# Another order of attention chunks, and an expert bias moved off the matmul engine

**Profile.** The page is one execution under the profiler, slowest core; times in us unless marked ns, Lnnn a source line. Parts: engine busy times, 40 slices in busy tenths (PEclk is TensorE's granted clock), DMA queues, the critical chain, the costliest instruction groups (busy, mean ns, idle before and its releaser), DMA issues.

```text
span 769.2 us, 14628 instructions
## 1 busy us (share of the span) xinstructions
PE 667.4 (87%) x5062; PEld 346.6 (45%) x5062; DVE 594.8 (77%) x1352; ACT 453.5 (59%) x922; POOL 206.9 (27%) x208
## 2 busy tenths in 40 slices
PE   4867889989898889999999999989868897998970
PEld 1522333332323434555444454433334466997960
DVE  6699989999999878878698698784224978787615
ACT  4400156757676666656768768787643643776741
POOL 7500230000000770032220310100000576466770
PEclk9955599999999999999999999989898996899995
DMA  5348443010111101023222220120033012344436
GB/s 146 86 119 137 131 91 90 1 49 12 56 47 60 29 11 37 29 61 67 57 43 70 46 55 18 23 59 3 1 120 101 26 49 66 52 62 58 55 34 165
DMA packets 59194, 46.53 MB, mean 60 GB/s; under 512 B 6305, under 2 KB 51617, under 8 KB 59121
## 3 DMA queue, kind: packets, MB, share of 16 engines
q1 hardware_dynamic: 48562, 36.32, 17.9%
q0 software_dynamic: 10560, 9.29, 8.3%
HBM read 27.96 MB, written 17.43 MB: 59 GB/s over the span
## 4 chain that ended last, share of the span: by engine, by line
PE 46%; DVE 29%; DMA 7%; issue 7%; POOL 5%; ACT 5%; ACTq 0%; SPq 0%; POOLq 0%; DVEq 0%
DVE part_max L1233 14%; PE bank L1710 13%; PE bank L1695 8%; PE bank L1676 7%; DMA acc_d<-arena,add_to 5%; PE bank L1699 2%; PE bank L1811 2%; POOL token_of L921 2%; PE bank L1680 2%; PE bank L1601 1%; ACT arena L1021 1%; PE bank L1591 1%; PE bank L1797 1%; PE bank L1635 1%; PE bank L1760 1%
## 5 line engine op out<-in xcount | busy, mean ns | idle before, releaser
L1021 ACT ACTIVATE arena<-bank 128x512 f32<-128x512 f32 (+3 forms) x640 | 299.3, 538 | 183.0 <-PE bank L1699 108.6
L1233 DVE TENSOR_REDUCE part_max<-bank 128x1 f32<-128x512 f32 (+3 forms) x640 | 350.0, 602 | 43.6 <-PE bank L1676 21.7
L1676 PE MATMUL bank<-k_stack,q_stack 60*128 60x512 bf16 (+3 forms) x640 | 188.0, 380 | 22.0 <-DVE part_max L1233 19.8
L1695 PE MATMUL bank<-q_stack,k_stack 60*128 60x512 bf16 (+3 forms) x640 | 172.8, 357 | 3.8 <-ACT arena L1021 3.4
L1710 PE MATMUL bank<-arena,v_aug 128*32 128x512 f32 (+3 forms) x1280 | 155.9, 560 | 4.8 <-ACT arena L1021 4.6
L1676 PEld LDWEIGHTS bank<-k_stack,q_stack 60*128 60x128 bf16 x640 | 50.1, 94 | 131.9 <-DVE part_max L1233 112.9
L1695 PEld LDWEIGHTS bank<-q_stack,k_stack 60*128 60x128 bf16 x640 | 50.3, 95 | 70.0 <-ACT arena L1021 57.3
L955 POOL DMA_INDIRECT acc_d<-arena,add_to x39 | 61.8, 1585 | 37.6 <-ACT arena L1098 30.1
L1680 PE MATMUL bank<-hide_q,ident_b 64*128 64x128 bf16 x512 | 71.5, 236 | 0.0
L935 POOL DMA_INDIRECT sums_d<-arena,token_of x16 | 25.3, 1584 | 170.6 <-DVE arena L1344 163.2
L1699 PE MATMUL bank<-hide_k,ident_b 64*128 64x128 bf16 x512 | 58.8, 221 | 0.0
(11 more groups left out here) (271 smaller groups left out, 766.1 us busy)
## 6 DMA issues: line engine op xcount, KB each, us to landing
arena<-in_fc_dram SPq DMA_DIRECT2D x32, 256.0 KB, 2.8
rows_d<-arena SPq DMA_DIRECT2D x3, 890.5 KB, 6.8
lay1b<-rows_d SPq DMA_DIRECT2D x13, 205.5 KB, 2.7
acc_d<-zeros SPq DMA_DIRECT2D x2, 1088.0 KB, 5.7
q_stack<-in_w_dram SPq DMA_DIRECT2D x1, 2048.0 KB, 9.0
arena<-acc_d SPq DMA_DIRECT2D x8, 256.0 KB, 4.8
q_stack<-q_d SPq DMA_DIRECT2D x32, 48.0 KB
q_stack<-max_part SPq DMA_DIRECT2D x96, 2.0 KB
```

The source lines that it names most:

```text
L1021: act.activation(probsT[:, n % NP, lo:QC], bank[2 + n % 3][:, lo:QC], ACT.Exp).then_inc(probsT_ready, 1)
L1233: dve.reduce_max(part_max[:, k % 3, j % 2 * (G // 2) + j // 2, a, kc:kc + 1], bank[MAX_BANKS[n % 3]][:, 0:w], AX.X).then_inc(max_read, 1)
L1676: mm = pe.matmul(bank[MAX_BANKS[n % 3]][:, 0:w], q_stack[rows, c, slot, P * a:P * (a + 1)], k_stack[rows, g, QC * kc:QC * kc + w], start=T ...
L1695: mm = pe.matmul(bank[2 + n % 3][:, lo:QC], k_stack[rows, g, P * kt:P * (kt + 1)], q_stack[rows, c, slot, lo:QC], start=True, stop=True)
```

**Old kernel.**

| what | value |
|---|---|
| time, median of 3 runs | 770.2 us (762.67 to 775.19) |
| profiled execution, time | 771.01 us |
| profiled execution, span | 769.2 us |
| PE busy | 667.4 us (87%) |
| DVE busy | 594.8 us (77%) |
| ACT busy | 453.5 us (59%) |
| POOL busy | 206.9 us (27%) |
| mean granted clock of PE, share of full speed | 0.909 |
| chain that ended last | PE 46%, DVE 29%, DMA 7%, issue 7% |

**Computes.**

```python
# first layer, attention: 16 heads, 4 groups of keys and values, causal, with a slope per head
scores = einsum('bhgqd,bhkd->bhgqk', qg, k) * scale
attn = softmax(scores + where(causal, slopes * rel, -inf))
s = einsum('bhgqk,bhkd->bhgqd', attn, v) ... @ Wo + bo
# first layer, experts: each of 16 experts takes its 128 best tokens
xe = xn[top_k(logits.T, 128)]
h = gelu(xe @ fc1.T + fc1_bias)
y = h @ fc2.T + fc2_bias
output = zeros.at[idx].add(y * gates); output = output / gate_sums
x = x + s * silu(output)
```

**Modification.** The last three groups are no longer taken one after the other: after the four chunks of group 0 come the three chunks of quarter 3, then those of quarters 2, 1 and 0, with the groups in alternating order. The finish of a quarter may start once the last chunk of that quarter has its output. The bias of the experts' outputs is laid out by the host as 128 equal rows, loaded into another tile (1 MB in place of 8 KB), multiplied by the gate on GpSimd, and added on VectorE in the operation that applies the gate to the product. The product with the row of ones is gone, and the scheduler's duration for `y_begun` is 0.55 in place of 0.95.

```diff
--- before.py
+++ after.py
@@ -60,7 +60,7 @@
              "take": ("scalar", 0.25, 0.28), "hidden": ("vector", 0.55, 0.69), "y": ("vector", 0.55, 0.5),
              "attnT": ("scalar", 0.9, 0.6), "s0": ("vector", 1.1, 0.69), "xn1": ("scalar", 0.9, 0.6)}
 MAX_PER_EXP, ROWS_LATER = 1.0, 12
-FIRST_HALF = {"hidden_begun": 0.55, "y_begun": 0.95}
+FIRST_HALF = {"hidden_begun": 0.55, "y_begun": 0.55}
 NEG_BIG = -1e38
 
 
@@ -203,7 +203,11 @@
 
 
 def schedule():
-    chunks = [(g, c) for g in range(KVH) for c in (range(NCH) if g % 2 == 0 else reversed(range(NCH)))]
+    chunks = [(0, c) for c in range(NCH)]
+    for c in reversed(range(NCH)):
+        rest = [(g, c) for g in range(1, KVH)]
+        chunks += rest if c % 2 else reversed(rest)
+    last_of = {c: k for k, (g, c) in enumerate(chunks)}
     max_units, first_max, quads = [], [0], []
     for k, (g, c) in enumerate(chunks):
         max_units += [(k, 2 * pair + half, a, kc) for pair in range(G // 2) for a in range(TPC) for kc in range(c + 1)
@@ -290,7 +294,7 @@
                 options.append((0.2, *topk[0]))
         elif experts and experts[0][0] in ("take", "hidden_begun", "hidden", "y_begun", "y"):
             options.append((SIDE_LATE, *experts[0]))
-        if finish and not experts and not topk and (finish[0][0] != "attnT" or at["turn_out"] >= n_chunks - finish[0][1]):
+        if finish and not experts and not topk and (finish[0][0] != "attnT" or at["turn_out"] > last_of[finish[0][1]]):
             options.append((SIDE_LATE, *finish[0]))
         options = [(urgency, t.earliest(kind, i), kind, i) for urgency, kind, i in options]
         soonest = min((start for _, start, _, _ in options), default=float("inf"))
@@ -380,7 +384,6 @@
         ident_b = sb("ident_b", [P, 2, P], BF16)
         hide_q = sb("hide_q", [P, 2, P], BF16)
         hide_k = sb("hide_k", [P, 2, P], BF16)
-        ones_row = sb("ones_row", [1, P])
         zeros = sb("zeros", [P, ACCW])
         bn = sb("bn", [P, TT, 6])
         mv = sb("mv", [P, TT, 2])
@@ -446,7 +449,6 @@
         positions_f, pos_f, pos_rest = (part(11776 + QC * i, QC)[0:NB] for i in range(3))
         x_route = part(14336, TT, D)
         unused_row = part(13320, ROW)
-        fc2b = xrow[0:1, :, :].rearrange("p a d -> p (a d)")[:, 0:E0 * D]
 
         probsT = part(0, NP, QC)
         out_tok = part(4096, TT, D)
@@ -463,6 +465,8 @@
         rest1 = lay1b[:, :]
         w1 = lay1[:, 0:4096].rearrange("p (e f) -> p e f", e=E1)
         w2 = lay1[:, 4096:8192].rearrange("p (e f) -> p e f", e=E1 * FT)
+        fc2b = rest1[:, 1024:1024 + E0 * D]
+        gated_bias = rest1[:, 3072:3072 + BATCH * D].rearrange("p (i d) -> p i d", d=D)
         ws1 = rest1[:, 0:512]
         ws2 = rest1[:, 512:1024].rearrange("p (e f) -> p e f", e=FT)
         PP = rest1[:, 1024:1024 + T + 1]
@@ -576,6 +580,7 @@
         fc1_in = [sem(f"fc1_in{i}") for i in range(2)]
         fc2_in = [sem(f"fc2_in{i}") for i in range(2)]
         fc2b_in = sem("fc2b_in")
+        gated_bias_ready = sem("gated_bias_ready")
         taken_in = [sem(f"taken_in{i}") for i in range(BATCH)]
         gelu0_ready = sem("gelu0_ready")
         scattered = sem("scattered")
@@ -755,8 +760,7 @@
                         sp.dma_start(ws1, ws1_d).then_inc(shared_in, 16)
                         sp.dma_start(ws2, ws2_d.rearrange("(a p) d -> p a d", p=P)).then_inc(shared_in, 16)
                 elif kind == "candidates":
-                    sp.wait_ge(x_route_ready, 1)
-                    sp.dma_start(fc2b, fc2b_d.rearrange("(o e) d -> o (e d)", o=1)).then_inc(fc2b_in, 16)
+                    sp.dma_start(fc2b, fc2b_d).then_inc(fc2b_in, 16)
 
                     sp.wait_ge(cands_ready, 1)
                     sp.dma_start(cand_val_d.rearrange("e s r -> s e r"), cand_val).then_inc(cands_out, 16)
@@ -860,7 +864,6 @@
             link(pool.tensor_tensor(mean_sq[:, :], mv[:, :, 1], rstd[:, :], ALU.mult))
             link(pool.tensor_tensor(mean_sq[:, :], mean_sq[:, :], rstd[:, :], ALU.mult))
             inverse_root(rrms[:, :], mean_sq[:, :]).then_inc(rrms_ready, 1)
-            pool.memset(ones_row[:, :], 1.0)
             pool.memset(combine[:, :, :], 1.0)
             positions(iota8[:, :], 1, 0)
             pool.iota(list_start[:, :], pattern=[[0, 1]], base=0, channel_multiplier=SEGS * CAP,
@@ -928,6 +931,11 @@
                     pool.indirect_dma_start(
                         taken[:, n % BATCH, :], None, table_d,
                         bass.IndirectOffsetOnAxis(ap=token_of[:, n:n + 1], axis=0)).then_inc(taken_in[n % BATCH], 16)
+                elif kind == "take":
+                    pool.wait_ge(fc2b_in, 16)
+                    pool.wait_ge(taken_in[n % BATCH], 16 * (n // BATCH + 1))
+                    pool.tensor_scalar(gated_bias[:, n % BATCH, :], fc2b[:, D * n:D * (n + 1)],
+                                       taken[:, n % BATCH, D + n:D + n + 1], None, ALU.mult).then_inc(gated_bias_ready, 1)
                 elif kind == "scatter":
                     pool.wait_ge(side_read, side_at["y", n])
                     if n:
@@ -1341,8 +1349,9 @@
                         dve.wait_ge(scattered, 16 * (n - 1))
                     gate = taken[:, n % BATCH, D + n:D + n + 1]
                     dve.tensor_copy(weighted[:, n % 2, D:D + 1], gate)
-                    dve.tensor_scalar(weighted[:, n % 2, 0:D], bank[6][:, 0:D], gate, None, ALU.mult
-                                      ).then_inc(side_read, 1)
+                    dve.wait_ge(gated_bias_ready, n + 1)
+                    dve.scalar_tensor_tensor(weighted[:, n % 2, 0:D], bank[6][:, 0:D], gate, gated_bias[:, n % BATCH, :],
+                                             ALU.mult, ALU.add).then_inc(side_read, 1)
                 elif kind == "f0":
 
                     dve.wait_ge(sums_in, 16)
@@ -1591,15 +1600,12 @@
                         pe.matmul(bank[6][:, P * a:P * (a + 1)], fc1T[:, n % 2, P * a:P * (a + 1)], takenT,
                                   start=True, stop=True)
                 else:
-                    if n == 0:
-                        pe.wait_ge(fc2b_in, 16)
                     if n % BATCH == 0:
                         pe.wait_ge(gelu0_ready, n // BATCH + 1)
                     pe.wait_ge(fc2_in[n % 2], 16 * (n // 2 + 1))
-                    pe.matmul(bank[6][:, 0:D], ones_row[:, :], fc2b[:, D * n:D * (n + 1)], start=True, stop=False)
                     for a in range(FT // 2):
                         pe.matmul(bank[6][:, 0:D], hidden0[:, n % BATCH, P * a:P * (a + 1)],
-                                  fc2T[:, n % 2, P * a:P * (a + 1)], start=False, stop=False)
+                                  fc2T[:, n % 2, P * a:P * (a + 1)], start=(a == 0), stop=False)
 
             def side(kind, n):
 
@@ -1866,7 +1872,7 @@
         "wT": turned, "b2_all": padded(np.concatenate([g['L1_ffn_b2'], g['L1_ffn_bs2'].reshape(1, -1)]))})
     return {"x": g['L0_attn_qkv'], "first_w": first, "rest_w": rest,
             "fc1": g['L0_ffn_fc1_weight'].transpose(0, 2, 1), "fc2": g['L0_ffn_fc2_weight'].transpose(0, 2, 1),
-            "fc2b": g['L0_ffn_fc2_bias'], "w1": g['L1_ffn_w1'], "w2": g['L1_ffn_w2'], "ws1": g['L1_ffn_ws1'],
+            "fc2b": rows(g['L0_ffn_fc2_bias']), "w1": g['L1_ffn_w1'], "w2": g['L1_ffn_w2'], "ws1": g['L1_ffn_ws1'],
             "ws2": g['L1_ffn_ws2']}
```

**Estimate beforehand.** The prediction took DVE as the limit before about 250 us and PE from there until the attention ends at about 569 us. It summed 770.2 - 7 (bias) - 6 (order) = 757 us, range 745 to 770 us.

**After the run.** Run time went up by 2.1%.

The changed kernel takes 781.11 us (median, 778.65 to 782.63) against 768.69 us for the kernel before (median of four runs, 762.67 to 775.19; three of them are those of the table ahead). The ratio is 1.0214, with a 95% interval of 1.0173 to 1.0255: slower by some 2%, outside the range of 745 to 770 us.

What follows compares the result with a forecast made beforehand.

Steps and rivals of the forecast that it cites:

- The work is the same, so only idle time can go.: The new order of chunks: it leaves the work unchanged and can only remove idle time, about 6 us at the end.
- A tail shorter by 6 us: End of the attention: attnT for chunk 0 follows the last output at once, not behind chunk 1's finishing work; about 6 us saved.
- The middle is 97% busy and I give it nothing.: The order's effect on the middle of the attention: PE is 97% busy there, so no saving was counted.
- the array's stretch: From about 250 us until the attention ends at about 569 us, where PE was said to bound the kernel.
- 7 us from the product of a row of ones with the bias row: Experts' bias, in the PE-bound stretch: 16 matmuls disappear, 7.7 us of PE records with 2.8 us idle ahead; 7 us saved.
- The 1 MB load: Replicated bias, loaded while DMA engines have room: may hold up the candidates by a few microseconds, which the experts can absorb.
- A slower kernel by idle PE between the short chunks, 775 us.: Three shortest chunks, now consecutive: each loses 6.1 us in round trips, 18 us against 13 saved; no chance of its own.

**Why the prediction was wrong.**

The prediction moved the chunks of the attention (a chunk is one group of four heads and one quarter of the queries) and left the experts where they were. The main cause of the 2% is that they didn't stay there. With the new order, as the list scheduler weaves it, the last of the 16 experts' outputs is added to the sums (its scatter starts) at 538.5 us, 6 us before the last product of the attention at 544.7 us; before, it was at 499.5 us, 69 us ahead of the end at 568.7 us. Each quarter of the queries has a finish, a chain of short steps that needs these sums. The finishes of quarters 3 and 2 had lain within the attention, and that of quarter 1 up to its s0 product; now all three run alone behind it, each 11.9 us of handing over between PE, DVE, GpSimd and ACT, with 8.8 us ahead of them in which the sums land and are divided. From the end of the attention to the start of quarter 0's finish it is 42.8 us in place of 8.0. The attention ends 24.0 us earlier, and the gate of the second layer still comes 12.1 us later.

Two runs show that the lateness of the experts is the cause. With only the scheduler's constant of urgency for the experts' steps lowered from 1.0 to 0.5, new order and new bias kept, the last scatter starts at 462.5 us, the three finishes lie within the attention again, and the kernel takes 765.3 us, level with the kernel before beside it (766.6 us; the changed kernel was 2.1% above its own). With only that constant raised to 1.2 in the old kernel, the last scatter slips from 499.5 to 527.5 us, the finishes of quarters 2 and 1 come behind the attention, and the time rises by 1.5%, to 777.9 us. The first shows that the lateness is needed for the loss, the second that it is enough for most of one. The old kernel with 0.5 was not run; that early experts are a gain in themselves is made unlikely by the kernel with the old order and the new bias, where they ended 16.7 us earlier and the time was 0.4% up.

Point by point:

- **"The work is the same, so only idle time can go."** This is the step that failed. It counted the idle time that the order could take away, and not what it could uncover. A finish waits for the experts' sums as well as for its quarter's attention. The prediction looked at the second condition alone, and left the experts where the old trace had them, ending at 499.5 us. Yet a list scheduler makes the order, and it weighs the experts' steps anew against the attention's products at each point. The lateness grows by groups of four: the fourth expert's output is read 13.3 us earlier than before (331.5 us), the eighth 5.7 us later (395.4), the twelfth 11.7 us later (454.0), the sixteenth 38.9 us later (537.8 against 498.9). Between the twelfth and the thirteenth 60.6 us pass in place of 31.2, with 176 records of products with the values in place of 80. With the order alone changed the kernel took 796.4 us, 3.9% more, with the last scatter at 554.2 us. Why the scheduler puts the products of the late, shorter chunks ahead of the experts (they may leave DVE and ACT close to running dry, which its rule weighs) was argued and not tested.
- **A tail shorter by 6 us, because chunk 0's finish no longer stands behind chunk 1's.** Right in mechanism and size, but only once the experts are early; in the changed kernel the tail grew. From the last attention product to the last gate product it is 22.7 us in the kernel before (568.7 to 591.4), 58.8 us in the changed one, and 16.4 us with the new order and early experts (572.8 to 589.2): 6.3 us less than before. But the attention itself then ended 5.9 us later than with the old order and the same bias (572.8 against 566.9), so nothing was left.
- **"The middle is 97% busy and I give it nothing."** As a reading it is true of 350 to 500 us, but not of 250 to 300, which the prediction also put in the array's stretch: there PE was busy for 45.16 of 50 us before, and the granted clock was 0.80 to 0.83 in the kernels with the new order, 0.97 in those with the old. The Trainium skill says, in "TensorE: Matmul & The Clock Gate", section "What's actually happening", that the array's clock is set from how busy it has been of late; the trace agrees in direction, as in the changed kernel the level fell at 252 us, at the end of 1.05 us of idle time, in a stretch where PE was busy for 3.69 of 5 us, and came back in one where PE was busy for 4.45 of 5 us. Which idle time brings a fall these rows don't tell: in the kernel before PE was busy for 3.56 of 5 us from 260 us on, and the level stayed at 1.00. Whether this is where the 5.9 us went is open: PE waits 3.5 us there until GpSimd has ranked the chosen tokens (1.2 us before), and with that step and the gathers behind it moved 14 products later PE only stood longer, 6.6 us around 290 us, and the time stayed (766.5 us, with early experts) or rose (788.1 us, in the changed kernel).
- **7 us from the product of a row of ones with the bias row, taken off the array.** Hardly any of it came with the old order: the kernel with the bias moved alone took 768.3 us, 0.4% above the one before. The experts ended 16.7 us earlier (last scatter at 482.8 us), but the attention only 1.8 us (566.9 against 568.7), and the gate too. Part of what PE was spared became idle time: from 300 to 560 us it stood idle for 14.8 us in place of 11.7. A stall of PE behind the experts' sums is only a small part of that, as the kernel before has it too (busy for 1.93 of 5 us against 2.73). Where the rest went stays open. With the new order the ratio to the kernel before is 1.021 with the bias moved and 1.039 without, and the attention ends 14.4 us earlier with it (544.7 against 559.1), twice what was counted. The scheduler's duration for the step changed with it, so neither is the product alone. The 1 MB load did not delay the choice of tokens: with the old order PE waited 1.3 us for the ranks of the chosen tokens with it and 1.2 us without.
- **A slower kernel by idle PE between the short chunks, 775 us.** This rival came within 6 us of the measured 781 us by luck, as its mechanism did not appear: between 500 and 540 us, where the small chunks lie, PE was busy for 38.6 of 40 us (18.92 and 19.64 of 20), and with early experts the same chunks in the same order gave 765.3 us.

**What to carry to other kernels.**

When a static scheduler makes the order, a changed input can change every later choice: before pricing a reordering, ask for each piece of hidden work what lets it start, and whether all of those still come before the cover ends. An engine that is 97% busy says how long the covered stretch is, not what will still be covered; here the attention ended 24 us earlier and the kernel 12 us later. And the busy time of a matmul is not what its removal pays, even on a busy array: 7.7 us of records gave an attention that ended 1.8 us earlier in the old order and, with the scheduler's duration changed too, 14.4 us earlier in the new one.

**What the runs showed of the hardware.**

- The same small product takes nearly twice as long at the lower clock. The eight records of an s0 product took 1.16 us in the kernel before, at 520.9 us (granted clock 1.00), and 2.08 us in the kernel after, where the granted clock was 0.50 between 560 and 580 us (1.2 of 2.4 GHz). Being woven into the attention does not protect it: with early experts the first s0 product, at 479.7 us, took 2.07 us, with a granted clock of 0.59 from 475 to 480 us.
- The lower clock is still the smaller part of an uncovered finish. Its three steps on the array took 2.08, 1.09 and 1.11 us alone, and 1.16, 0.63 and 0.66 us within the attention. As an estimate from these, 1.8 of each 11.9 us are the clock, and the rest is what one engine hands to the next.
- The addition of the gated bias took VectorE no longer: the operation on 128x128 elements took 342 ns with the third operand from SBUF (341 to 344), and 342 ns without (340 to 345).
